# Newton reciprocal from a ScalarE seed in the attention, with residual and moments formed tile by tile in the first expert stage

### Which function is being tuned?

```python
def ffn(x):                                   # 8 experts, hidden 256, top 1
    xn = x * scale * rsqrt(mean(x**2) + 1e-6)
    e = argmin(dist2(xn, centroids))          # one expert per token
    a, g = split(xn @ up_w[e])
    return (a * silu(g)) @ down_w[e] + x

def attention(x):                             # 8 batches of 512 tokens, 128 units
    r, k, v = split(x @ W_rkv + b_rkv)
    r, k = sigmoid(r), exp(k); kv = k * v
    u1, u2 = decaying_scan(kv), decaying_scan(k)       # along the 512 tokens
    y = (u1 + gamma * kv) / (u2 + gamma * k + 1e-6) * r
    return y @ W_o + b_o

x = x + 0.5 * ffn(layernorm(x))
x = x + attention(layernorm(x))
x = x + 0.5 * ffn(layernorm(x))
```

### What does the change do?

In the attention DVE's `reciprocal` is replaced. ACT forms a seed as exp(-ln(d)) in two passes over 128x512; DVE forms d * seed and then (d * seed - 2) times the numerator, which POOL has multiplied by the seed; the sign goes into a negated output weight. The reference's division is thus one Newton step from the seed. The step `inverse` of ACT stands at the head of iteration i, ahead of the small `seed` for the row statistics; POOL's `scaled` (formerly `gated`) stands directly behind `denominator`, ahead of the gathers and scatters of the same iteration; DVE waits for it at the end of the iteration.

In the first expert stage the residual row is now formed from the gathered row, with two factors that travel with it (ACT `base_rows`), added by DVE straight from PSUM (`y_sum`), and DVE takes the moments of each finished tile (`y_moments`). The six moments are stored behind the row, and the attention stage gathers both. So there is no residual add and no `bn_stats` for the attention's layer norm in that stage any more, only a small copy. Rings of buffers are larger (6 gathered tiles for 4, four groups of output for two).

```diff
-GATHER_BUFS = 4
+GATHER_BUFS = 6
-OUT_BUFS = 2 * OUT_GROUP
+OUT_RING = 4
+OUT_BUFS = OUT_RING * OUT_GROUP
+XN_W = TOKEN
+X1_W = D + 6
...
@@ POOL
             def denominator(b):
...
                 if b >= 2:
-                    pool.wait_ge(inv_ready, b - 1)
+                    pool.wait_ge(gate_ready, b - 1)
                 pool.tensor_tensor(den_r[:, b % 2, :], den[:, :], ex_r1[:, b % 2, :], ALU.mult).then_inc(den_ready, 1)
-            def gated(b):
+            def scaled(b):
...
                 pool.wait_ge(inv_ready, b + 1)
-                if b >= 2:
-                    pool.wait_ge(att_done, b - 1)
-                pool.tensor_tensor(gate_t[:, b % 2, :], num[:, b % 2, :], inv[:, b % 2, :], ALU.mult).then_inc(gate_ready, 1)
+                pool.tensor_tensor(num[:, b % 2, :], num[:, b % 2, :], inv[:, b % 2, :], ALU.mult).then_inc(scaled_ready, 1)
...
                 if j >= GATHER_BUFS:
                     pool.wait_ge(xt_transposed, j - GATHER_BUFS + 1)
+                    pool.wait_ge(base2_ready, j - GATHER_BUFS + 1)
...
             for i in range(B + 2):
                 if 2 <= i < B + 2:
                     denominator(i - 2)
+                    scaled(i - 2)
                 if i + Y_AHEAD < B:
                     for t in range(BT * (i + Y_AHEAD), BT * (i + Y_AHEAD + 1)):
                         gather_y(t)
...
                     scatter_rows(i - 7)
-                if 2 <= i < B + 2:
-                    gated(i - 2)
@@ ACT
+            def inverse(b):
+                act.wait_ge(den_ready, b + 1)
+                if b >= 2:
+                    act.wait_ge(gate_ready, b - 1)
+                step.after(step.mark(nc.scalar.activation(inv[:, b % 2, :], den_r[:, b % 2, :], ACT.Ln)))
+                nc.scalar.activation(inv[:, b % 2, :], inv[:, b % 2, :], ACT.Exp, scale=-1.0).then_inc(inv_ready, 1)
...
             for i in range(B + DEPTH):
+                if 2 <= i < B + 2:
+                    inverse(i - 2)
                 seed(ROW_GROUPS + i, rows[i % 2])
...
-                    if f == 0 and j < TILES:
-                        base(j)
-                    if f == 1 and j < SLOT_TILES:
-                        base_rows(j)
+                    if j < SLOT_TILES:
+                        base_rows(f, j)
@@ DVE
+                def y_sum(j):
+                    n = SLOT_TILES * f + j
+                    dve.wait_ge(down_done, n + 1)
+                    dve.wait_ge(base2_ready, n + 1)
+                    v.tensor_tensor(out_buf(f, j), y_ps[n % 2][:, 0:D], out_buf(f, j), ALU.add).then_inc(y_ready, 1)
+                def y_moments(j):
+                    dve.wait_ge(y_ready, j + 1)
+                    s = j % OUT_BUFS
+                    v.bn_stats(y_out[:, s, D:X1_W], y_out[:, s, 0:D]).then_inc(y_measured, 1)
...
                     if j < SLOT_TILES:
                         hidden(j)
+                    if j >= DOWN_LAG:
+                        y_sum(j - DOWN_LAG)
                     if j + 2 < SLOT_TILES:
                         x_lo(j + 2)
-                    if j >= DOWN_LAG:
-                        y_copy(j - DOWN_LAG)
+                    if f == 0 and j >= DOWN_LAG:
+                        y_moments(j - DOWN_LAG)
...
-                    v.tensor_tensor(xv[:, rows_b], xv[:, rows_b], yv[:, rows_b], ALU.add).then_inc(x1_ready, 1)
-                    dve.wait_ge(x1_ready, b + 1)
-                for t in tiles:
-                    moments.mark(row_moments(rows[b % 2], 0, t, BT * b + t))
+                dve.wait_ge(y_gathered[b], 16 * BT)
+                moments.mark(v.tensor_copy(rows[b % 2]["stats"][:, 0, :, :], x1[:, BT * b:BT * (b + 1), D:X1_W]))
...
                 rows_9(r, BT * (i - DEPTH) if i >= DEPTH else None, a)
                 if s is not None:
+                    dve.wait_ge(inv_ready, s + 1)
+                    step.after(step.mark(v.scalar_tensor_tensor(den_r[:, s % 2, :], den_r[:, s % 2, :], LARGEST, inv[:, s % 2, :],
+                                                                ALU.min, ALU.mult)))
+                    dve.wait_ge(scaled_ready, s + 1)
                     if s >= 2:
-                        dve.wait_ge(gate_ready, s - 1)
-                    dve.wait_ge(den_ready, s + 1)
-                    v.reciprocal(inv[:, s % 2, :], den_r[:, s % 2, :]).then_inc(inv_ready, 1)
+                        dve.wait_ge(att_done, s - 1)
+                    v.scalar_tensor_tensor(gate_t[:, s % 2, :], den_r[:, s % 2, :], 2.0, num[:, s % 2, :],
+                                           ALU.subtract, ALU.mult).then_inc(gate_ready, 1)
```

More of the change, by code:

```diff
@@ L43 @@
 LN_EPS, RMS_EPS, DEN_EPS = 1e-5, 1e-6, 1e-6
+LARGEST = 3.0e38
 ROUND = 1.5 * 2.0 ** 23
-GATHER_BUFS = 4
+GATHER_BUFS = 6
 DVE_SUMS = 2
@@ L146, in macaron @@
         wo = sb("wo", [P, D])
+        wo_neg = sb("wo_neg", [P, D])
         den_eps = sb("den_eps", [P, 1])
@@ L189, in macaron @@
         exp2_i = sb("exp2_i", [P, 2], I32)
-        alpha_a = sb("alpha_a", [P, BT])
-        alpha_b = sb("alpha_b", [P, BT])
+        alpha_a = sb("alpha_a", [P, ROW_TILES])
+        alpha_b = sb("alpha_b", [P, ROW_TILES])
         iota_part = sb("iota_part", [P, 1])
@@ L227, in macaron @@
         exp_i = sb("exp_i", [1, SLOT_TILES], I32)
-        gathered = sb("gathered", [P, GATHER_BUFS, D])
+        gathered = sb("gathered", [P, GATHER_BUFS, XN_W])
         xt_hi = sb("xt_hi", [P, XT_BUFS, P], F32R)
@@ L234, in macaron, with out_buf @@
         ht = sb("ht", [P, HT_BUFS, 2 * P])
-        y_out = sb("y_out", [P, OUT_BUFS, D])
+        y_out = sb("y_out", [P, OUT_BUFS, X1_W])
         def slot_rows(f, j):
-            return slot_rows2[:, j, 0:D] if f else gathered[:, j % GATHER_BUFS, :]
-        def out_buf(j):
+            return slot_rows2[:, j, :] if f else gathered[:, j % GATHER_BUFS, :]
+        def out_buf(f, j):
+            if f == 0:
+                return y_out[:, j % OUT_BUFS, 0:D]
             full = TILES * ROW_W // D
@@ L338, in macaron @@
         y_ready = sem("y_ready")
-        y_stored = [sem(f"y_stored{i}") for i in range(2)]
+        y_measured = sem("y_measured")
+        y_stored = [sem(f"y_stored{i}") for i in range(OUT_RING)]
         y_gathered = [sem(f"y_gathered{b}") for b in range(B)]
@@ L354, in macaron @@
         inv_ready = sem("inv_ready")
+        scaled_ready = sem("scaled_ready")
         gate_ready = sem("gate_ready")
         att_done = sem("att_done")
-        x1_ready = sem("x1_ready")
         x2_ready = sem("x2_ready")
@@ L397, in _ @@
                 xn_written(sp, 0, b)
+                sp.wait_ge(ab_ready, 2 * (b // ROW_BATCHES + 1))
                 here = slice(BT * b, BT * (b + 1))
-                sp.dma_start(xn_tiles[:, here, :], xn[:, here, :]).then_inc(xn_stored, 16)
+                sp.dma_start(xn_tiles[:, here, :], rows_out[:, here, 0:XN_W]).then_inc(xn_stored, 16)
             sp.wait_ge(rows_filled, 1)
@@ L402, in _ @@
             for g in range(OUT_GROUPS):
-                sp.wait_ge(y_ready, OUT_GROUP * (g + 1))
-                s = OUT_GROUP * (g % 2)
+                sp.wait_ge(y_measured, OUT_GROUP * (g + 1))
+                s = OUT_GROUP * (g % OUT_RING)
                 sp.dma_start(y_tiles[:, OUT_GROUP * g:OUT_GROUP * (g + 1), :],
-                             y_out[:, s:s + OUT_GROUP, :]).then_inc(y_stored[g % 2], 16)
+                             y_out[:, s:s + OUT_GROUP, :]).then_inc(y_stored[g % OUT_RING], 16)
             def pad_tiles():
@@ L427, in load_tile @@
                     sp.wait_ge(prefilled, 16)
-                over, had = (min(B, ((n * ROW_W - 1) // L + 1) if n else 0) for n in (k + 1, k))
+                over, had = (min(B, ((n * ROW_W - 1) // (BT * X1_W) + 1) if n else 0) for n in (k + 1, k))
                 if over > had:
@@ L467, in _ @@
             step.after(step.mark(pool.memset(empty_row[:, :], 0.0)))
+            last_token = pool.to_reg(TOKENS - 1)
             pool.memset(empty_row[:, TOKEN:TOKEN + 1].bitcast(I32), TOKENS).then_inc(rows_filled, 1)
@@ L488, in scatter_rows @@
                 xn_written(pool, 1, b)
-                pool.wait_ge(ab_ready, 2 * (b + 1))
+                pool.wait_ge(ab_ready, 2 * (ROW_GROUPS + b + 1))
                 for t in range(BT * b, BT * (b + 1)):
@@ L494, in gather_y @@
             def gather_y(t):
[L496 removed]
+                pool.indirect_dma_start(x1[:, t, :], None, y_dram,
                                         bass.IndirectOffsetOnAxis(ap=pos_i[:, t:t + 1], axis=0)
@@ L537, in _ @@
             pool.iota(rows_out[:, :, TOKEN:TOKEN + 1].bitcast(I32), [[P, TILES]], base=0, channel_multiplier=1).then_inc(tokens_filled, 1)
-            for s in range(2):
-                pool.wait_ge(y_stored[s], 16 * sum(1 for g in range(OUT_GROUPS) if g % 2 == s))
+            for s in range(OUT_RING):
+                pool.wait_ge(y_stored[s], 16 * sum(1 for g in range(OUT_GROUPS) if g % OUT_RING == s))
             for t in range(Y_AHEAD * BT):
```

(73 more changed lines are left out.)

25 lines of the change are left out of this document (8 added, 17 removed).

### What did one profiled run look like?

One profiled execution on the slowest core, in us unless ns is written; L12 is line 12 of the kernel. 1 busy time (PEld: TensorE's weight loads), 2 busy tenths in 40 slices (PEclk: granted clock), 3 DMA queues, 4 the chain that ended last, 5 costly groups with the idle time before them and its releaser, 6 DMA issues.

```text
span 323.1 us, 5601 instructions
## 1 busy us (share of the span) xinstructions
PE 236.4 (73%) x1266; PEld 183.9 (57%) x1269; DVE 240.3 (74%) x755; ACT 185.5 (57%) x490; POOL 200.6 (62%) x211
## 2 busy tenths in 40 slices
PE   3992279999999346564936728594637989999991
PEld 3992147899999312232624324454435569999981
DVE  4986855666666445999999999699998766666661
ACT  2479207888886306252363636456114778888880
POOL 7440037766661277867768537567977677676676
PEclk9999999999999958757769585667555599999998
DMA  6897002333334212101010000101013354441100
GB/s 184 263 297 211 0 16 57 77 97 93 99 77 78 59 49 51 31 26 30 3 34 16 18 0 1 37 1 37 9 40 99 98 163 135 133 115 51 43 32 13
DMA packets 27880, 23.20 MB, mean 72 GB/s; under 512 B 4538, under 2 KB 24137, under 8 KB 27848
## 3 DMA queue, kind: packets, MB, share of 16 engines
q1 hardware_dynamic: 23304, 13.71, 15.2%
q0 software_dynamic: 4544, 9.12, 10.7%
HBM read 13.04 MB, written 10.23 MB: 72 GB/s over the span
## 4 chain that ended last, share of the span: by engine, by line
DVE 35%; PE 34%; issue 14%; POOL 10%; ACT 3%; DMA 3%; SPq 0%; POOLq 0%; ACTq 0%; DVEq 0%
PE y_ps L1339 7%; DVE down_raw L1208 6%; POOL out L504 5%; PE up_ps L1312 4%; PE up_ps L1314 4%; PE up_ps L1313 4%; PE ht_ps L1328 4%; DVE rows_stats L772 3%; POOL x_xn L496 3%; PE tr L1243 2%; DVE up_raw L1159 2%; PE up_ps L1257 2%; PE tr L1303 2%; DVE rows_mean L785 2%; DVE x_xn L1192 2%
## 5 line engine op out<-in xcount | busy, mean ns | idle before, releaser
L480 POOL DMA_INDIRECT gathered<-xn_scratch,src_tok x39 | 36.9, 947 | 39.2 <-DVE src_tok L994 22.8
L1012 DVE TENSOR_TENSOR hid<-up_ps,silu 128x256 f32<-128x256 f32 x78 | 33.1, 425 | 31.6 <-ACT silu L626 31.2
L1339 PEld LDWEIGHTS y_ps<-down_half,ht 128*128 128x128 f32 x312 | 46.0, 190 | 7.5 <-issue 1.6
L1339 PE MATMUL y_ps<-down_half,ht 128*128 x312 | 47.8, 275 | 0.2
L496 POOL DMA_INDIRECT x_xn<-y_scratch,pos_i x32 | 33.6, 1052 | 21.3 <-DMA y_scratch<-y_out 12.5
L504 POOL DMA_INDIRECT out<-rows_mem,x_xn x36 | 35.4, 983 | 15.7 <-issue 13.4
L609 ACT ACTIVATE rows_log<-rows_arg 128x12 f32<-128x12 f32 x12 | 2.5, 212 | 67.0 <-DVE rows_arg L802 67.0
L618 ACT ACTIVATE xt_hi<-tr,cols 128x128 fp32r<-128x128 f32 x78 | 28.6, 367 | 20.7 <-PE tr L1303 20.1
L491 POOL DMA_INDIRECT slot_scratch<-rows_mem,pos x32 | 32.6, 1020 | 10.8 <-issue 8.5
L1312 PE MATMUL up_ps<-up_hi,xt_hi 128*128 x78 | 38.2, 489 | 1.5 <-DVE xt_lo L1003 1.5
L1003 DVE SCALAR_TENSOR_TENSOR xt_lo<-tr,cols,xt_hi 128x128 fp32r<-128x128 f32 x78 | 27.2, 350 | 13.3 <-ACT xt_hi L618 5.9
(11 more groups left out here) (224 smaller groups left out, 612.7 us busy)
## 6 DMA issues: line engine op xcount, KB each, us to landing
x_xn<-slot_scratch SPq DMA_DIRECT2D x39, 72.0 KB, 2.0
y_scratch<-y_out SPq DMA_DIRECT2D x13, 192.0 KB
x_xn<-in_L_attn_inputs SPq DMA_DIRECT2D x8, 256.0 KB, 5.0
up_raw<-in_L_ffn_up_w SPq DMA_DIRECT2D x1, 2048.0 KB, 9.5
xn_scratch<-x_xn SPq DMA_DIRECT2D x8, 256.0 KB, 3.5
slot_scratch<-empty_row SPq DMA_DIRECT2D x9, 72.0 KB, 3.0
gathered<-xn_scratch,src_tok POOLq DMA_INDIRECT x39, 2.6
out<-rows_mem,x_xn POOLq DMA_INDIRECT x36
```

What stands on the lines that cost most here:

```text
L480: pool.indirect_dma_start(gathered[:, j % GATHER_BUFS, :], None, xn_dram, bass.IndirectOffsetOnAxis(ap=src_tok[:, j:j + 1], axis=0)).then_ ...
L1012: v.tensor_tensor(hid[:, n % HID_BUFS, :], up_ps[n % 2][:, 0:HID], silu[:, n % 2, :], ALU.mult).then_inc(hid_ready, 1)
L1339: last = mm(y_ps[n % 2][:, 0:D], ht[:, n % HT_BUFS, c * P:(c + 1) * P], down_half[:, at], start=c == 0, stop=c == 1)
```

### What were the times without the change?

| | before |
|---|---|
| time, median of 3 runs | 323.85 us (322.68 to 324.35) |
| profiled execution: time, span | 324.77 us, 323.1 us |
| busy PE / DVE / ACT / POOL | 236.4 / 240.3 / 185.5 / 200.6 us |
| share of the chain of waits: DVE, PE, issue, POOL, ACT | 35%, 34%, 14%, 10%, 3% |
| DVE reciprocals, L1208, 8 of 128x512 | 26.8 us |
| ACT scaling of kv by gamma, L731, 128x512, one | 0.71 us |
| first expert stage, about | 48 to 109 us |
| attention stage, about | 109 to 254 us |
| second expert stage, about | 254 us to the end |

### Faster or slower?

Run time went up by 5.3%.

The changed kernel takes 341.67 us (median of 10 runs, 339.31 to 343.22) against 324.19 us (median of 10, 322.51 to 325.93). The ratio is 1.0532, 95% interval 1.0491 to 1.0574: slower by 5.3%, 17.5 us. The profiled execution took 341.55 us, its span is 339.8 us.

The account below looks back on a forecast made before the run. DVE was taken to bound the attention, PE the first expert stage. With 5 us won up to iteration 3, 7 to 9 lost in iterations 4 to 9 and the second expert stage 2 to 3 later: 326 us, range 316 to 332.

Parts of the forecast that it names:

- The wait itself: Attention, from iteration 4: DVE waits for normalisation, scaling and POOL's add and multiply, 4.9 us less 0.7, so 4.2 us.
- First expert stage: no more than half a microsecond: First expert stage: DVE gains about 39 moments, 9 us, inside its free time; at most half a microsecond lost.
- the sum: Whole kernel: DVE work removed and added, new waits and POOL's loop, first expert stage nearly unchanged; together 326 us.
- 5 us won up to iteration 3: Attention up to iteration 3, where DVE still forms the numerator: 5 us won.
- 7 to 9 us lost in iterations 4 to 9: Attention, iterations 4 to 9: DVE's new wait and POOL's longer loop lose 7 to 9 us.
- The loop through POOL: Attention: gathers or scatters follow POOL's multiply and precede the next denominator, seed and row factors; about 16 us against 13.5.
- Half of the 27 us of DVE time stays won: Attention: waits overlap with DVE work better than counted, keeping half the 27 us; about 314 us; faster by over 0.5%: 0.33.
- the other side: Attention: strongest way to a faster kernel, waits overlapping with DVE work; about 314 us; faster by over 0.5%: 0.33.
- the 27 us of the sum: Attention: DVE's net saving of 3.4 us per batch over eight batches, 27 us, if DVE stayed busy.

### Why was the prediction wrong?

The direction was right, the size was not: 326 us was forecast, with a range up to 332, and 341.67 us was measured.

The main cause of the slowdown is one chain in the attention, from iteration 4 on: POOL's add and multiply of the numerator hang on ACT's scaling, which stands behind ACT's normalisation, which starts only when DVE has formed the row factors. The change made two things wait for the end of this chain within the iteration: DVE's second Newton pass (4.40 us in each of iterations 4 to 7 and 2.56 us in 8 and 9, 22.7 us in all), and POOL's gathers, scatters and next denominator, which now stand behind its multiply. When DVE formed the numerator itself, so that POOL's multiply no longer came behind ACT's normalisation and scaling and POOL's add, both waits were gone and the kernel took 324.38 us instead of 341.67. With the reciprocal and the old order of POOL's steps back it took 326.08 us. With the order alone back, and DVE still waiting, it took 332.65 us. By these medians 9.0 of the 15.6 us that the Newton form costs come by POOL's order and 6.6 by DVE's wait; by the attention's stretch in the profiled executions (136.90, 129.70 and 120.20 us) it is 7.2 and 9.5. Both parts are real, and which is the larger stays open.

A second loss is nearly made good by the change itself. The first expert stage handed its results over 6.9 us later, and the residual add and the moments that DVE no longer has gave most of that back: 2.3 us ahead of the attention's first scan, and, with the reciprocal back, 4.6 us behind it. What is left, 1.9 us by the medians, is within the noise.

- **The wait itself: right.** It was forecast as 4.2 us, from the rows of ACT's normalisation, its scaling and two passes of POOL. Measured: 4.40 us in iterations 4 to 7.

- **"First expert stage: no more than half a microsecond": wrong, and of the terms of the sum the one furthest off.** DVE's added work did fit, as argued: DVE is busy for 37.2 of 53 us there. What failed is that no wait was charged for the gathered buffers: the change made each serve a second reader, ACT's residual row, and the next gather waits for that. The lead of a gather over its use fell from 5.34 to about 3.8 us while landings take up to 5.4 us, the last transpose came 5.7 us later, and the attention's first gather of results 6.9 us later. The larger ring of six buffers in the diff was read as more slack, without subtracting how much later a buffer comes free. With eight buffers the lead was 6.76 us and the stage ended 4.6 us earlier, which shows the lead as the cause of most of it. In the whole kernel that was worth only 1.9 us beside the other loss, within the noise, and 3.0 us with the numerator on DVE.

- **"5 us won up to iteration 3": wrong.** These two iterations took 24.95 us before (scans of `u_k` at 129.71 and 154.66 us) and 26.0 us after (134.32 and 160.32 us). There is no wait of DVE's last pass here, since DVE forms the numerator. But ACT's two passes for the reciprocal's seed (`inverse`) stand ahead of the small seed for the row factors in ACT's program, so the row factors wait for those passes and for POOL's denominator ahead of them. In iteration 2 the denominator and the small seed's own input were ready together, at 141.5 us, and DVE stood idle for 1.68 us until the seed's result came, instead of 0.52 us. DVE's numerator pass took 2.43 us there instead of 0.74, beside POOL. In iteration 3 the copy of the moments waited 2.23 us for gathers that POOL had started late. And the next scan came 0.87 and 0.96 us behind DVE's last pass, because ACT's normalisation and what follows it were late. The prediction counted what DVE no longer does, and not what the row factors and the gathers wait for. Moving `inverse` alone behind the small seed was not tried. The page "PSUM — Partial Sum Buffer" of the Trainium skill says in its section "Engine vs sequencer instructions" that the queues of ScalarE, VectorE and GpSimd are strict first in, first out. The trace agrees: ACT's seed of 0.20 us follows the two passes of `inverse` in each iteration; in iteration 9 its input was ready at 244.5 us and it ran at 249.91 us, behind `inverse`, which had waited for the denominator, while ACT stood idle for 8.71 us.

- **"7 to 9 us lost in iterations 4 to 9": mis-sized, 12.1 us.** From the scan of iteration 4 to the end of iteration 9 it was 83.6 us before and 95.7 us after. The loop through POOL was forecast as about 16 us against 13.5; measured were 15.4, 19.0, 15.9, 15.9, 14.0 and 15.4 us, of which the 19.0 and the second 15.9 (and the last 15.4 only behind its end) hold a choice of expert. Before, the same iterations took 13.1, 16.0, 12.7, 17.8, 11.8 and 12.2 us. The forecast's own figures do not give its term either: 2.5 us in each of six iterations would be 15 us, not 7 to 9. What the sum left out is again the data for the next batch: POOL's gathers start only after its multiply, so DVE waited for them 3.66 us in iteration 5 and 2.34 us in iteration 6. When the step was moved behind the gathers, with DVE's wait of 4.4 us still there, the kernel took 332.65 us: 9.0 us less by the medians, 7.2 us less in the attention's stretch of the profiled executions.

- **The sum.** First stage and its stores +6.9; up to the first scan -2.3, because residual add and moments are gone; iterations 2 and 3 +1.1; iterations 4 to 9 +12.1; the rest up to the second expert stage -1.0; the second expert stage 0. Together 16.8 us, and the spans differ by 16.7 us. The forecast had about 0, -5 and +7 to +9 where the trace has +6.9, -1.2 and +12.1. So 6.9 us of the miss are the first stage, 3.8 us the gain up to iteration 3 that did not come, and 3 to 5 us iterations 4 to 9.

- **"Half of the 27 us of DVE time stays won": the other side did not come.** DVE's busy time fell by 28.3 us between the first scan and the second expert stage, and all of it turned into idle time (7.8 us before, 48.2 us after). That this is close to the 27 us of the sum is in part luck: three of the eight batches have their residual add and moments ahead of that stretch, and the instructions that the sum names account for only about 21 us of it. The rest is mostly small row instructions of DVE, fewer of which were stretched beside POOL. Even with the numerator on DVE the Newton form is no gain over the reciprocal that the runs can tell: 324.38 and 326.08 us, ratios to the kernel before 1.0019 and 1.0045, with intervals that overlap.

### What carries over to other kernels?

Work taken off the bounding engine is won only if that engine does not then wait for where the work went; write down for each new wait what its producer waits for, to the end, and whether that leads back to the bounding engine in the same iteration. A long instruction on the bounding engine may be hiding a chain on the others: here ACT's normalisation and scaling and most of POOL's add ran beside a 3.34 us reciprocal, and nothing on DVE waited for POOL's multiply behind them in the same iteration. Ask also what stands behind a waiting step in the same engine's program: here that cost about as much as the wait itself. And when a buffer gets a second reader, compare the lead of its refill, not the number of buffers, with the slowest landing in the trace.

### What did the runs show of the hardware that was not expected?

Some DVE and POOL instructions take far longer when they run beside each other. In the changed kernel's timeline of iterations 2 and 3:

```profile
136.50 1.22 DVE L1164 TENSOR_TENSOR_SCAN u_kv<-lam_row,kv 128x512 f32<-128x512 f32 x1
136.61 1.86 POOL L503 DMA_INDIRECT x_xn<-y_scratch,pos_i  x1 [0.30 <-ACT up_raw L712]
...
137.89 2.43 DVE L1173 SCALAR_TENSOR_TENSOR num<-kv,gamma,u_kv 128x512 f32<-128x512 f32 x1
138.49 1.27 POOL L519 TENSOR_TENSOR den<-up_raw 128x512 f32<-128x512 f32 x1
...
152.68 1.26 POOL L522 TENSOR_TENSOR den_r<-den,up_raw 128x512 f32<-128x512 f32 x1
152.85 1.13 DVE L1138 COPY rows_stats<-x_xn 128x24 f32<-128x24 f32 x1 [2.23 <-DMA x_xn<-y_scratch,pos_i]
```

The numerator's pass takes 0.74 us alone and 2.43 us beside POOL, whose own pass keeps its 1.27 us; the copy of 24 columns takes 0.16 us alone and 1.13 us beside POOL's multiply; POOL's issue of an indirect gather takes 0.94 us alone and 1.86 us beside DVE's scan. With the numerator on DVE in all iterations four of the eight passes took 1.75 us or more. The prediction priced a gather's issue at 0.95 us throughout, and no DVE instruction as stretched.

The page "SBUF — State Buffer" of the Trainium skill, section "SBUF: two separate sides", says that DVE operations in a 2-port perf mode or with two SBUF inputs contend with POOL operations (those with two inputs only where the POOL operation reads SBUF) for one pair of ports, which the one that starts first holds for its whole instruction. The rows fit: DVE's numerator pass and its scan have two inputs in SBUF, and in each pair one engine keeps its usual time while the other is stretched. The copy reads one input only; whether it ran in such a mode no row shows.
